# Down projection in fp32r with the gates on the up products, summed over experts in PSUM

## The diff under test

The weights of all experts, w2 too, are split into high and low fp32r parts in the attention steps 3 to 14 (ScalarE makes the high part, GpSimd the low part), and are loaded in steps 0 to 12. The gates are transposed, stored to DRAM, and read back broadcast over all 128 partitions, 2 MB for each half of the batches, into the space that `q_rows` and `k_rows` leave. The second up product is multiplied by the gates (VectorE), then by the silu (GpSimd); ScalarE and VectorE split the result. The down product is three fp32r products of 512 columns per half c, with channels on the partitions, and all experts add up in one PSUM bank; at the end of each half of the batches the sum is copied, transposed and added to `res`. A down product follows its up product two chunks later instead of one. In attention step 1 ScalarE copies `attn_oT` before the high part of the self batch instead of behind it. `rest_x` and `parts_x` share the space of `rest` and `parts`.

```diff
+BEHIND = 2
+FIRST_SPLIT = 3
+WEIGHT_STEPS = [0, 1, 2, 3, 5, 6, 7, 8, 9, 10, 11, 12]
 # TensorE
             def down(k):
+                half, e = divmod(k, NE)
-                for bb in range(HB):
-                    for c in range(NC):
-                        mm = pe.matmul(bank_r[k % 2][:, bb * P:(bb + 1) * P], hid[:, k % 2, c, bb * P:(bb + 1) * P],
-                                       w2_sb[:, k % NE, c, :], start=(c == 0), stop=(c == NC - 1))
-                mm.then_inc(down_ready, 1)
+                for c in range(NC):
+                    pe.wait_ge(hid_hi_done, NC * k + c + 1)
+                    for w, h in ((w2_lo, hid_hi), (w2_hi, hid_hi), (w2_hi, hid_lo)):
+                        if h is hid_lo:
+                            pe.wait_ge(hid_lo_done, NC * k + c + 1)
+                        mm = pe.matmul(bank_r[half][:, :], w[:, e, c, :], h[:, k % 2, c, :],
+                                       start=(e == 0 and c == 0 and w is w2_lo),
+                                       stop=(e == NE - 1 and c == NC - 1 and h is hid_lo), skip_group_check=True)
+                mm.then_inc(down_ready if e < NE - 1 else y_ready, 1)
+                    if (n, g) == (NA, 0):
+                        turn_gates(0)
                     for kind, k, c in items_behind(n, g):
+                        if (kind, k, c) == WIDE_ITEM:      # ("up", 5, 0)
+                            turn_gates(1)
 # SyncE
+            def widen_gates(half):
+                sp.wait_ge(gatesT_taken, half + 1)
+                for b in range(HB):
+                    sp.dma_start(gate_rows[half, :, b, :], gatesT[b * NE:(b + 1) * NE, half, :]).then_inc(gates_out, 16)
...
+                sp.wait_ge(gates_out, (half + 1) * HB * 16)
+                for j in range(2):
+                    es = slice(j * HB, (j + 1) * HB)
+                    sp.dma_start(wide_gates[half][:, es, :],
+                                 gate_rows[half, es].rearrange("e b t -> (e b t)").rearrange("(o x) -> o x", o=1)
+                                 .to_broadcast([P, HB * HB * P])).then_inc(gates_wide[half], 16)
 # ScalarE
                     if g == 3:
-                        if n + LEAD_PREP < NB:
-                            hi_self(n + LEAD_PREP)
...
                             act.activation(attn_oT[:], bank_m[:, 0:P], ACT.Copy).then_inc(oT_taken, 1)
+                        if n + LEAD_PREP < NB:
+                            hi_self(n + LEAD_PREP)
+                    if g == 2 and 0 <= n - FIRST_SPLIT < SPLITS:
+                        split_hi(n - FIRST_SPLIT)
+            def hidden_hi(k, c):
...
+                act.activation(hid_hi[:, k % 2, c, :], hid[:, k % 2, c, :], ACT.Copy).then_inc(hid_hi_done, 1)
 # VectorE
-            def add_expert(k):
+            def gate_up(k, c):
                 half, e = divmod(k, NE)
+                dve.wait_ge(up_ready, NC * k + c + 1)
+                if e == 0 and c == 0:
+                    dve.wait_ge(gates_wide[half], 32)
...
+                dve.tensor_tensor(gated[:, k % 2, c, :], up_banks[c][1][:, :], wide_gates[half][:, e, :], ALU.mult)\
+                    .then_inc(gated_done, 1)
+            def hidden_lo(k, c):
...
+                dve.tensor_tensor(hid_lo[:, k % 2, c, :], hid[:, k % 2, c, :], hid_hi[:, k % 2, c, :].bitcast(F32),
+                                  ALU.subtract).then_inc(hid_lo_done, 1)
 # GpSimd
-            def split_w(k):
+            def split_lo(i):
+                src, hi_, lo_ = weights_of(i)
+                pool.wait_ge(w_hi_done, i + 1)
+                pool.tensor_tensor(lo_, src, hi_.bitcast(F32), ALU.subtract).then_inc(w_split, 1)
+            def hidden(k, c):
...
+                pool.tensor_tensor(hid[:, k % 2, c, :], silu_sb[:, k % 2, c, :], gated[:, k % 2, c, :], ALU.mult)\
+                    .then_inc(hid_done, 1)
```

More of the change, by code:

```diff
@@ L63 @@
 LAG = 2
-FIRST_WEIGHTS = 12
+FIRST_SPLIT = 3
+BEHIND = 2
 PR = 3
@@ L125, in decoder_block @@
         gate_sb = sb("gate_sb", [P, NE], F32)
-        w_hi = sb("w_hi", [P, 2, 2, NHID], F32R)
-        w_lo = sb("w_lo", [P, 2, 2, NHID], F32R)
-        w2_sb = sb("w2_sb", [P, NE, NC, P], F32)
+        w_hi = sb("w_hi", [P, NE, 2, NHID], F32R)
+        w_lo = sb("w_lo", [P, NE, 2, NHID], F32R)
+        w_room = sb("w_room", [P, 2, 2, 2, NHID], F32)
+        w2_hi = sb("w2_hi", [P, NE, NC, P], F32R)
+        w2_lo = sb("w2_lo", [P, NE, NC, P], F32R)
         res = sb("res", [P, NB, P], F32)
@@ L150, in decoder_block @@
         parts = sb("parts", [P, 2, PARTS, P], BF16)
[L151 to L154, removed]
+        rest_x, parts_x = rest, parts
+        q_room = sb("q_room", [P, NB, NH * P], BF16)
+        k_room = sb("k_room", [P, NB, NH * P], BF16)
+        q_rows = q_room[0:ROWS, :, :].rearrange("p b (h t) -> p b h t", h=NH)
+        k_rows = k_room[0:ROWS, :, :].rearrange("p b (h t) -> p b h t", h=NH)
         v_aug = sb("v_aug", [P, NB, NH, DH + 1], F32)
@@ L177, in decoder_block @@
         gates = sb("gates", [P, NB, NE], F32)
[L179 to L182, removed]
+        wide_gates = [room[:, 0:HB, :].bitcast(F32).rearrange("p r x -> p (r x)").rearrange("p (e t) -> p e t", e=NE)
+                      for room in (q_room, k_room)]
+        gatesT = sb("gatesT", [HB * NE, 2, P], F32)
+        silu_sb, hid = [q_room[:, at:at + 2, :].bitcast(F32).rearrange("p k (c t) -> p k c t", c=NC) for at in (HB, HB + 2)]
+        gated = k_room[:, HB:HB + 2, :].bitcast(F32).rearrange("p k (c t) -> p k c t", c=NC)
+        hid_hi = sb("hid_hi", [P, 2, NC, HB * P], F32R)
+        hid_lo = sb("hid_lo", [P, 2, NC, HB * P], F32R)
+        yT = probs[:, 0:2, :]
+        fresh_rows = nc.dram_tensor("fresh_rows", (FRESH, NH * P), BF16, kind="Internal").ap()
+        gate_rows = nc.dram_tensor("gate_rows", (2, NE, HB, P), F32, kind="Internal").ap()
         scratch = nc.dram_tensor("scratch", (NA, PARTS, DH, NH * P), BF16, kind="Internal").ap()
@@ L235, in decoder_block @@
         x_hi_done, x_split, w_hi_done, w_split = sem("x_hi_done"), sem("x_split"), sem("w_hi_done"), sem("w_split")
-        up_ready, silu_done, hid_done, down_ready, y_taken = (
-            sem("up_ready"), sem("silu_done"), sem("hid_done"), sem("down_ready"), sem("y_taken"))
-        y_part, out_done = sem("y_part"), sem("out_done")
+        gatesT_ready, gatesT_taken = sem("gatesT_ready"), sem("gatesT_taken")
+        gates_out, gates_wide = sem("gates_out"), [sem("gates_wide0"), sem("gates_wide1")]
+        up_ready, silu_done, gated_done, hid_done = sem("up_ready"), sem("silu_done"), sem("gated_done"), sem("hid_done")
+        hid_hi_done, hid_lo_done, down_ready = sem("hid_hi_done"), sem("hid_lo_done"), sem("down_ready")
+        y_ready, yT_taken, y_turned, y_added = sem("y_ready"), sem("yT_taken"), sem("y_turned"), sem("y_added")
+        out_done = sem("out_done")
         CHUNKS = 2 * NE
         items = []
-        for k in range(CHUNKS + 1):
+        for k in range(CHUNKS + BEHIND):
             if k < CHUNKS:
                 items += [("up", k, c) for c in range(NC)]
-            if k >= 1:
-                items.append(("down", k - 1, 0))
+            if k >= BEHIND:
+                items.append(("down", k - BEHIND, 0))
         TAIL = NA + 2
@@ L251, in decoder_block, with weights_of, w2_room @@
         EARLY_UP = (NA - 1, 3)
-        FIRST_SPLITS = [(NA - 2, 2), (NA - 1, 3)]
-        GATE_STEP, GATE_ITEM = (NA - 1, 2), 4
+        GATE_STEP, GATE_ITEM = (NA - 1, 2), ("up", 4, 0)
+        WIDE_STEP, WIDE_ITEM = (NA - 1, 3), ("up", 5, 0)
+        Y_COPY, Y_TURN, Y_ADD = ("up", NE + BEHIND, 0), ("up", NE + BEHIND, 1), ("up", NE + BEHIND + 1, 0)
+        def weights_of(i):
+            if i < NE:
+                return w_room[:, i // 2 % 2, i % 2], w_hi[:, i], w_lo[:, i]
+            pair = i - NE
+            es = slice(2 * pair, 2 * pair + 2)
+            return w2_room(pair), w2_hi[:, es], w2_lo[:, es]
+        def w2_room(pair):
+            return w_room[:, pair // 2, pair % 2].rearrange("p a (c d) -> p a c d", d=P)
+        SPLITS = NE + NE // 2
+        WEIGHT_STEPS = [0, 1, 2, 3, 5, 6, 7, 8, 9, 10, 11, 12]
         def items_behind(n, g):
@@ L268, in decoder_block, with wait_down @@
         up_banks = [bank_a, bank_b]
+        def wait_down(engine, k):
+            if k < NE - 1:
+                engine.wait_ge(down_ready, k + 1)
+            elif k == NE - 1:
+                engine.wait_ge(y_ready, 1)
+            else:
+                engine.wait_ge(down_ready, k)
         block = stack.enter_context(nc.Block())
@@ L335, in _ @@
             stack_self(3)
+            sp.wait_ge(q_zero[NB - 1], 1)
+            sp.dma_start(fresh_rows[1:FRESH], q_room[PAD_ROW + 1:SHIFT_ROW + 2, NB - 1, :]).then_inc(fresh_kept, 16)
+            sp.dma_start(fresh_rows[0:1].rearrange("o (a t) -> o a t", a=NH // GH), one_rows[0:1].unsqueeze(1).to_broadcast([1, NH // GH, GH * P]))\
+                .then_inc(fresh_kept, 16)
             for n in range(FIRST, NA):
@@ L343, in _ @@
```

(157 more changed lines are left out.)

44 lines of the change are left out of this document (15 added, 29 removed).

## The computation

```python
x = x + attn(layernorm(x)); x = x + xattn(layernorm(x), ctx)
xt = layernorm(x)
top_logits, sel = top_k(xt @ w_gate, 2);  probs = softmax(top_logits)
h = silu(xt @ w1[e]) * (xt @ w3[e])          # for every expert e, hidden size 256
out = x + sum_e gate[e] * (h @ w2[e])        # gate is probs where e was chosen, else 0
```

## The kernel as it stood

| | before |
|---|---|
| median of 3 runs | 213.56 us (213.18 to 213.57) |
| profiled execution, its time and its span | 213.04 us, 211.3 us |
| PE / DVE / ACT / POOL busy | 195.9 / 148.5 / 108.9 / 91.3 us |
| granted TensorE clock, 125 to 130 us | 0.50 |
| granted TensorE clock, 140 to 200 us | 1.00 |
| silu on ScalarE, 128x512 | 598 ns |
| hidden product on VectorE, 128x512 | 692 ns |
| low part of the weights on GpSimd, 128x512 | 1282 ns |
| last matmul to the end of the span | about 3.4 us |

### Profiler output for the unedited kernel

How to read it: one execution, slowest core, us unless ns; L and a number is a source line. 1 busy time by engine, 2 the same in 40 slices (tenths; PEclk the granted TensorE clock), 3 DMA queues, 4 the chain that set the end, 5 groups by cost and what they waited for, 6 DMA issues and landing times.

```text
span 211.3 us, 5141 instructions
## 1 busy us (share of the span) xinstructions
PE 195.9 (93%) x1836; PEld 148.0 (70%) x1836; DVE 148.5 (70%) x442; ACT 108.9 (52%) x232; POOL 91.3 (43%) x144
## 2 busy tenths in 40 slices
PE   6798779959999999999999989999999999999993
PEld 2497446646676766776566556688888888888883
DVE  7787778657877877888888777676566556555554
ACT  8575636566677676676566746422328222222220
POOL 7354252682122222667555674554334443334300
PEclk9999999999999999999999975999999999999999
DMA  4836687464565466764533490000000001000001
GB/s 122 236 76 143 160 197 162 99 143 82 140 139 115 113 123 129 155 136 109 126 86 111 144 293 3 2 0 5 0 0 3 0 0 50 3 0 0 0 3 50
DMA packets 32834, 18.27 MB, mean 86 GB/s; under 512 B 22738, under 2 KB 31130, under 8 KB 32810
## 3 DMA queue, kind: packets, MB, share of 16 engines
q1 hardware_dynamic: 32810, 17.95, 36.1%
HBM read 11.35 MB, written 5.77 MB: 81 GB/s over the span
## 4 chain that ended last, share of the span: by engine, by line
PE 61%; DVE 11%; POOL 3%; issue 3%; ACT 1%; DVEq 0%; ACTq 0%
PE bank_r L498 14%; PE bank_r L456 6%; PE bank_b L436 4%; PE bank_a L419 4%; PE bank_b L484 4%; PE bank_b L486 4%; PE bank_b L485 4%; PE bank_a L485 3%; PE bank_a L484 3%; PE bank_a L486 3%; PE bank_m L575 3%; DVE neg_max L804 3%; PE bank_m L548 2%; PE bank_a L423 2%; PE bank_n L594 2%
## 5 line engine op out<-in xcount | busy, mean ns | idle before, releaser
L804 DVE TENSOR_REDUCE neg_max<-bank_a 128x4 f32<-128x512 f32 x64 | 42.8, 677 | 3.5 <-PE bank_a L419 3.4
L734 ACT ACTIVATE probs<-bank_b 128x512 f32<-128x512 f32 x64 | 37.8, 599 | 9.2 <-PE bank_b L436 9.2
L498 PEld LDWEIGHTS bank_r<-w_sb,hid 128*128 128x128 f32 x256 | 30.7, 192 | 1.2
L498 PE MATMUL bank_r<-w_sb,hid 128*128 128x128 f32 x256 | 31.1, 275 | 0.0
L678 ACT ACTIVATE silu_sb<-bank_a 128x512 f32<-128x512 f32 x16 | 9.6, 598 | 35.3 <-PE bank_a L486 35.3
L419 PE MATMUL bank_a<-k_rows,q_rows 96*128 96x128 bf16 x256 | 24.7, 221 | 2.2 <-DMA k_rows<-scratch 1.4
L456 PE MATMUL bank_r<-probs,v_aug 128*9 128x128 f32 x512 | 26.6, 281 | 0.0
L1120 POOL TENSOR_SCALAR_AFFINE_SELECT probs<-probs 128x512 f32<-128x512 f32 x32 | 20.5, 651 | 12.2 <-ACT probs L734 12.0
L436 PE MATMUL bank_b<-q_rows,k_rows 96*128 96x128 bf16 x256 | 25.5, 223 | 0.0
L419 PEld LDWEIGHTS bank_a<-k_rows,q_rows 96*128 96x128 bf16 x256 | 16.3, 98 | 9.1 <-issue 3.0
L436 PEld LDWEIGHTS bank_b<-q_rows,k_rows 96*128 96x128 bf16 x256 | 19.1, 100 | 4.7 <-issue 0.6
(11 more groups left out here) (142 smaller groups left out, 392.2 us busy)
## 6 DMA issues: line engine op xcount, KB each, us to landing
q_rows<-scratch SPq DMA_DIRECT2D x16, 192.0 KB, 3.7
k_rows<-scratch SPq DMA_DIRECT2D x16, 192.0 KB, 3.9
w_sb<-in_L_ffn_w_dram SPq DMA_DIRECT2D x12, 256.0 KB, 3.4
scratch<-parts SPq DMA_DIRECT2D x8, 320.0 KB, 3.6
scratch<-parts_x SPq DMA_DIRECT2D x8, 320.0 KB, 3.6
q_rows<-fresh_rows SPq DMA_DIRECT2D x8, 72.0 KB
ctx_sb<-in_ctx_dram SPq DMA_DIRECT2D x1, 512.0 KB, 4.4
res<-in_x_dram SPq DMA_DIRECT2D x1, 256.0 KB, 3.8
```

What stands on the lines that cost most here:

```text
L498: mm = pe.matmul(bank_r[k % 2][:, bb * P:(bb + 1) * P], hid[:, k % 2, c, bb * P:(bb + 1) * P], w2_sb[:, k % NE, c, :], start=(c == 0), sto ...
L734: act.activation(probs[:, u % PR, :], bank_b[u % 2][:, :], ACT.Exp, scale=SCALE)\
L804: dve.tensor_reduce(neg_max[:, n % 2, g * GH:(g + 1) * GH], bank_a[u % 2][:, :].rearrange("p (h k) -> p h k", h=GH), AX.X, ALU.max, negate ...
```

## Expected

The prediction took TensorE to bound the kernel in the expert stage. It summed 213.56 − 5.6 (faster down products) + 9.5 (handover pause) + 1 (lower clock) + 1 (longer end) to about 219.5 us, and took 219.0, range 214.8 to 223.0.

## Measured

New time over old: 1.1117, so slower.

| | before | changed |
|---|---|---|
| median | 213.56 us (213.18 to 213.69) | 237.81 us (236.41 to 240.75) |
| ratio | | 1.1117 (95% interval 1.1066 to 1.1167) |
| profiled execution, its time and its span | 213.04 us, 211.3 us | 237.67 us, 235.8 us |
| PE / DVE / ACT / POOL busy, us | 195.9 / 148.5 / 108.9 / 91.3 | 201.4 / 164.7 / 133.3 / 122.0 |

The change made the kernel 11% slower.

The account below looks back on a forecast made before the run.

Parts of the forecast that it names:

- the read-back of the gates: At the handover to the expert stage: gates stored and read back as a 2.1 MB broadcast, TensorE still some 9 us.
- the attention may lose a little to GpSimd's splits: In the attention: GpSimd's weight splits may cost a little time; no size was given.
- idle room: In the attention: the weight splits leave the expert stage for idle time of ScalarE and GpSimd; no cost given.
- 1 us for the restart: Behind the handover pause: a lower clock was to add 1 us.
- 5 to 6 us gained over 16 chunks: In the expert stage: 6 fp32r down products replacing 16 float32 ones were to save this in all.
- The step of 0.3 to 0.38 us a chunk: In each expert chunk on TensorE: the saving from down products of about 1.40 us, where float32 ones ran 181.23 to 182.93.
- 1 us at the end: At the kernel's end: the longer chain behind the last up product was to add 1 us.
- the forecast sum of 219.5: Whole kernel: all priced terms added to the time before, about 219.5 us; 219.0 us was then taken.

## Review

### Why the prediction was wrong

It forecast slower, at 219.0 us (214.8 to 223.0), from 213.6; measured were 237.8 us. The direction and one of its two main reasons were right; the other was put at nothing, and the size was wrong.

**Right: the read-back of the gates.** The prediction put the pause at 9.5 us, from a store, a read of 2.1 MB at about 290 GB/s and VectorE's list in order. Measured: VectorE waited 9.38 us, and from the first up product of the first chunk to that of the second (chunk 0 to 1) passed 10.3 us more. With the read-back alone left out this stretch fell from 15.65 to 7.60 us, and the kernel took 228.2 us instead of 237.7 in its fastest execution (232.3 in the median of four). That the pause matched so well is part luck: the turned gates were copied 4.6 us after the first up product began, not 3, and from there to the first gated product passed 9.8 us, not 11.5.

**Wrong: "the attention may lose a little to GpSimd's splits", and "idle room".** This is the largest miss: the prediction gave the term no price, and the first chunk began 7.5 us later. GpSimd's 1.27 us subtraction, placed in each causal step, held short VectorE operations (a 128x16 cast took 824 ns on average instead of 276) on which TensorE's next transpose depends. Six causal steps took 42.1 us instead of 36.5. With the subtraction cut to 4 columns from step 9 on the cast took 296 ns and the kernel 227.3 and 230.7 us in its fastest executions; with the read-back left out besides, the six steps took 35.6 us. Idle time of GpSimd was not free, since work put there held another engine, VectorE, that in the kernel before was busy for 18.0 of the 20 us from 100 to 120. About 1.5 us of the 7.5 were lost earlier, by the second batch: TensorE waited 1.8 us there for the small transfer of `shift`, in a stretch that now also loads weights; that this is the cause was not tried.

**Wrong: 1 us for the restart.** The prediction saw a lower clock after the pause and nothing else. The stretch from the second to the fifth chunk's first up product (chunk 1 to 4) took 20.7 us, 5.2 more. It took 21.3 us without the read-back, and 19.9 with extra matmuls in the pause, which raised the clock behind it from 0.50 to 0.83. With the read-back and most of GpSimd's subtraction both left out, at a clock of 1.00, it took 18.5 us. So 3.1 us are left at full clock, and those come from the lists: the new splits of the hidden product stand ahead of attention's last batch on VectorE and ScalarE. In that kernel, moving the batch ahead brought the stretch from 18.5 to 14.7 us, though most of it was lost again two chunks later. The other 2.1 us went as the clock rose; that the clock alone is worth them was not shown.

**Mis-sized: 5 to 6 us gained over 16 chunks.** The step of 0.3 to 0.38 us a chunk was right, even low (4.58 to 4.18 us, 0.40). But only the stretch from chunk 4 to 15, eleven chunks, runs at that pace, and of its 4.4 us the kernel gives back 2.9 where TensorE waits for the copy of the first half's sum and 1.1 where the second half's gates are made (their read-back itself came in time, as forecast). Net: 0.3 us.

**Mis-sized: 1 us at the end.** The last chunk to the end took 1.8 us more.

These terms make up the miss: 7.5 for the attention, 4.2 more for the restart, 5.3 less gain, 0.8 each for pause and end, 18.6 us by the two profiles; by the medians, 237.8 against the forecast sum of 219.5, it was 18.3.

**The main cause of the outcome** is thus two things that the change put around its faster products: the gates' way through DRAM, and the weights' low parts on GpSimd inside the causal attention. A kernel that leaves both out (no gates, and from step 9 on low parts of 4 columns instead of 512) took 220.25 us: 17.6 of the 24.2 us lost came back, part of them through the clock, which stood at 1.00 from 90 us on instead of 0.90 (90 to 137 us) and 0.50 (153 to 162 us). The rest is the order at the handover, the two waits in the expert stage, the longer end and the early loss, against a gain in the faster products that alone would be 4 to 6 us, an estimate.

### What to carry to other kernels

Work moved into another engine's idle time has to be priced by what that engine can hold up, so look at which short operations run beside it and who waits for them. When a value must go through DRAM and back, the whole way stands in the list of the engine that waits, and everything behind that wait in the list waits too. When a new chain of stages is laid over the end of an old one, compare the order in every engine's list and put the old chain's last steps first.

### What the runs showed of the hardware

- GpSimd and VectorE held each other, both ways. In the expert stage, too, the low part of the hidden product on VectorE took 0.68 us or 1.10 us in turn in the steady chunks: a long one began at 185.54 us, 0.55 us before GpSimd's product ended, and ended 0.55 us behind it. GpSimd's product took 1.63 us at 195.70 us, where it began 0.46 us before a short one ended, and 1.30 us at 206.84 us, where no low part ran beside it. A 128x128 normalisation that took 0.34 us alone took 1.29 us beside GpSimd's product.
- The clock that TensorE lost stayed lost for many us. In the changed kernel TensorE was busy for 3.31 of the 5 us before 130 us, and its granted clock was 0.50, the lower of its two levels, from 130 to 140 us; it was 0.50 again from 153 to 162 us, behind a pause of 7.8 us. With the read-back and most of GpSimd's subtraction left out TensorE was busy for 3.83 of the 5 us before 130 us, and the clock stood at 1.00 from 90 us to the last chunk.
- Sixteen float32 products of 128 columns took 1.70 us and six fp32r products of 512 columns 1.39 us, so three fp32r products were faster than one in float32 by less than a fifth.
